# A decoder layer in fp32 on one core: the stacked keys of cross-attention as 96 and 128 whole rows, the mask's row by a transfer of its own

### What is the reference?

```
q = (x @ q_w + q_b).reshape(b, n, h, d)              # h = 16 heads, d = 16
kv = (context @ kv_w + kv_b).reshape(b, s, 2, h, d)  # s = 361
attn = jnp.einsum('bnhd,bshd->bhns', q, k) * scale
attn = jnp.where(context_mask[:, None, None, :], -jnp.inf, attn)
attn = jax.nn.softmax(attn, axis=-1)
out = jnp.einsum('bhns,bshd->bnhd', attn, v).reshape(b, n, c)
return out @ proj_w + proj_b
```

### What does the change do?

A half of the keys now lies in DRAM as 128 whole rows without a gap, in two buffers taken in turn (`n % 2`), without the mask's row. `keys_out` writes 128 rows of 1086 numbers in one run, `stack_keys` reads 96 rows. The mask is written once as 32 rows of 362 numbers into `mask_f`; a new SP step `load_mask(n)` copies a sequence's row eight times into row 96 of the stack's slot, and `rows(n, 0)` waits for it on a semaphore of its own for each slot.

```diff
             def keys_out(n, t):
-                    sp.dma_start(io["keys"][n, t, :, 0:2 * D2].rearrange("j r a s -> j r (a s)"),
+                    sp.dma_start(io["keys"][n % 2, t].rearrange("r a s -> r (a s)"),
                                  raw(k_parts[:, t]).rearrange("r a s -> r (a s)")).then_inc(k_out[t], 16)
             def stack_keys(n, t):
-                    sp.dma_start(raw(k_stack[0:MASK_ROW + 1, n % 3, J * t:J * t + J, :]),
-                                 io["keys"][n, t].rearrange("j r a s -> (r a) j s")[0:MASK_ROW + 1]).then_inc(k_in[t][n % 3], 16)
+                    sp.dma_start(raw(k_stack[0:STACK, n % 3, J * t:J * t + J, :]),
+                                 io["keys"][n % 2, t].rearrange("(j r) a s -> (r a) j s", j=J)).then_inc(k_in[t][n % 3], 16)
+            def load_mask(n):
+                if live(n):
+                    wait(sp, shifted_ready, 12 * (n - 2))
+                    sp.dma_start(raw(k_stack[MASK_ROW:MASK_ROW + 1, n % 3, :, :]),
+                                 io["mask_f"][n:n + 1, :].unsqueeze(1).to_broadcast([1, PAIRS, SC])).then_inc(mask_in[n % 3], 16)
...
                 load_x1(b + 2)
+                load_mask(b + 1)
                 queries_out(b + 1)
...
-            sp.dma_start(io["keys"][:, :, :, 2 * D2, 0, :].rearrange("n t j s -> n (t j) s"),
-                         mask_f.unsqueeze(1).to_broadcast([B, PAIRS, SC])).then_inc(mask_out, 16)
+            sp.dma_start(io["mask_f"], mask_f).then_inc(mask_out, 16)
...
                         pe.wait_ge(q_in[n % 3], 32 * (n // 3) + 32)
+                        pe.wait_ge(mask_in[n % 3], 16 * (n // 3) + 16)
...
-                            ("keys", (B, 2, PAIRS // 2, 2 * D2 + 1, 3, S2 + S2 % 2)), ("queries", (2, 2, PR, 3, S)),
+                            ("mask_f", (B, S2 + S2 % 2)), ("keys", (2, 2, PR, 3, S2 + S2 % 2)), ("queries", (2, 2, PR, 3, S)),
```

More of the change, by code:

```diff
@@ L498, in cross_attention @@
         x2_out = [sem(f"b_x2_out{p}") for p in range(2)]
-        q_in, max_in = ([sem(f"b_{n}{s}") for s in range(3)] for n in ("q_in", "max_in"))
+        mask_in, q_in, max_in = ([sem(f"b_{n}{s}") for s in range(3)] for n in ("mask_in", "q_in", "max_in"))
         k_in = [[sem(f"b_k_in{t}{s}") for s in range(3)] for t in range(2)]
```

### What does the profiler show before the change?

How to read it: one execution, slowest core, us unless ns; L and a number is a source line. 1 busy time by engine, 2 the same in 40 slices (tenths; PEclk the granted TensorE clock), 3 DMA queues, 4 the chain that set the end, 5 groups by cost and what they waited for, 6 DMA issues and landing times. The chain is left out here.

```text
span 2978.9 us, 29946 instructions
## 1 busy us (share of the span) xinstructions
PE 1475.2 (50%) x9898; PEld 1245.8 (42%) x9899; DVE 904.5 (30%) x2329; ACT 761.3 (26%) x2291; POOL 413.5 (14%) x352
## 2 busy tenths in 40 slices
PE   7999982223344333333434323333334333247998
PEld 7999981222333232332323322222333333235776
DVE  7898873101221111111211111111221111123443
ACT  7878751011121111111211111111121111111221
POOL 3454441000000000000000000000000000012222
PEclk9999995556665656556565566566665656668999
DMA  3222222122212111112212111112212111103100
GB/s 98 51 59 56 51 58 73 58 61 69 66 59 68 52 62 52 61 52 71 69 58 66 52 61 52 61 53 70 67 58 69 52 61 52 46 20 130 31 28 21
DMA packets 148414, 175.70 MB, mean 59 GB/s; under 512 B 75134, under 2 KB 129893, under 8 KB 147782
## 3 DMA queue, kind: packets, MB, share of 16 engines
q1 hardware_dynamic: 140982, 159.12, 17.6%
q0 software_dynamic: 3968, 7.63, 0.8%
q10 hardware_dynamic: 3344, 7.43, 0.7%
HBM read 115.51 MB, written 58.93 MB: 59 GB/s over the span
## 5 line engine op out<-in xcount | busy, mean ns | idle before, releaser
L758 PE MATMUL b_bank<-b_k_stack,b_q_stack 97*100 97x362 f32 x512 | 221.8, 472 | 1287.0 <-DVE b_neg_max L1028 665.8
L758 PEld LDWEIGHTS b_bank<-b_k_stack,b_q_stack 97*100 97x100 f32 x512 | 118.2, 244 | 1306.7 <-DVE b_neg_max L1028 675.6
L863 ACT ACTIVATE b_probs<-b_bank 120x400 f32<-120x400 f32 (+1 forms) x384 | 187.6, 503 | 1386.0 <-PE b_bank L769 1377.9
L1028 DVE TENSOR_REDUCE b_neg_max<-b_bank 100x1 f32<-100x361 f32 x512 | 248.4, 525 | 684.7 <-PE b_bank L758 677.6
L649 POOL TENSOR_TENSOR b_c_lo<-b_c_T,b_c_hi 128x724 fp32r<-128x724 f32 x32 | 55.4, 1732 | 1553.3 <-ACT b_c_hi L928 1553.3
L1034 DVE RECIPROCAL b_inv_sums<-b_sums 64x25 f32<-64x25 f32 x32 | 9.8, 306 | 679.3 <-DMA b_sums<-b_o_raw 679.3
L769 PE MATMUL b_bank<-b_q_stack,b_k_stack 99*120 99x200 f32 (+1 forms) x768 | 211.9, 371 | 5.8 <-DMA b_q_stack<-b_max_lo 2.8
L769 PEld LDWEIGHTS b_bank<-b_q_stack,b_k_stack 99*120 99x120 f32 (+1 forms) x768 | 183.9, 269 | 33.9 <-issue 15.3
L285 ACT ACTIVATE a_probs<-a_scores,a_neg_max 100x100 f32<-100x100 f32 x512 | 186.2, 370 | 3.9 <-DVE a_share L377 2.3
L1233 PE MATMUL c_bank<-gate_up,c_x_T 128*128 x512 | 159.8, 466 | 0.6 <-ACT c_x_T L1283 0.6
L790 PE MATMUL b_bank<-b_wp,gate_up 128*100 128x256 f32 x256 | 113.0, 619 | 88.8 <-POOL gate_up L655 88.4
(11 more groups left out here) (180 smaller groups left out, 2938.8 us busy)
## 6 DMA issues: line engine op xcount, KB each, us to landing
b_k_stack<-keys SPq DMA_DIRECT2D x64, 548.7 KB
keys<-b_k_parts SPq DMA_DIRECT2D x64, 543.0 KB
a_shareT<-shares SPq DMA_DIRECT2D x128, 100.0 KB, 3.0
b_c_T<-in_ctxT SPq DMA_DIRECT2D x32, 362.0 KB, 9.3
gate_up<-in_gate_up SPq DMA_DIRECT2D x15, 704.0 KB, 10.5
queries<-b_q_parts SPq DMA_DIRECT2D x32, 300.0 KB, 8.9
b_q_stack<-queries SPq DMA_DIRECT2D x64, 150.0 KB, 5.2
gate_up<-inverses SPq DMA_DIRECT2D x32, 200.0 KB
```

The source lines that it names most:

```text
L758: pe.matmul(stream_ps[t % 3][0:S, 0:SC], q_stack[0:MASK_ROW + 1, n % 3, t // 2, t % 2, :], k_stack[0:MASK_ROW + 1, n % 3, t // 2, :], star ...
L863: act.activation(probs[0:w, j, r % 2, :], exp_ps[e % 2][0:w, 0:4 * S], ACT.Exp).then_inc(exp_done, 1)
L1028: dve.tensor_reduce(neg_max[:, t:t + 1], stream_ps[t % 3][0:S, 0:S2], AX_X, ALU.max, negate=True).then_inc(max_done, 1)
```

### How long did it take before?

| | us |
|---|---|
| median of 3 runs (2974.76 to 2979.64) | 2976.13 |
| the profiled execution, its own time | 2980.73 |
| its span, first to last instruction | 2978.9 |
| PE busy in the span | 1475.2 (50%) |
| DVE, ACT, POOL busy | 904.5, 761.3, 413.5 |

### Did it help?

Run time went down by 48.3%.

| | before | changed |
|---|---|---|
| median, us | 2977.89 (2974.76 to 2985.73, 4 runs) | 1537.73 (1533.55 to 1549.41, 4 runs) |
| the profiled execution, its own time | 2980.73 | 1536.17 |
| its span | 2978.9 | 1534.3 |
| mean granted clock | 0.696 | 0.923 |

The ratio is 0.5168, interval 0.5138 to 0.5198.

A forecast was written before the change was run, and what follows sets the result against it. One DMA engine carrying the 97-row stack read was taken as the bound; 2980.7 - 1304 (29 periods at 45.0 us less) - 137 (ahead of the first reciprocal) = 1540 us, forecast range 1470 to 1610 (chance 0.58).

The forecast's parts named there:

- The period: One position of cross-attention, reciprocal to reciprocal: 21.9 us after the change, between 19.9 and 27.1, over 29 periods.
- the stretch ahead of the first reciprocal: From 497.4 to 678.4 us, where PE waits for the same transfers: 137 us go, some 2 us of waits left.
- The stack's read: Read of stacked keys, 96 rows instead of 97: all 16 DMA engines instead of one, 3.3 us for two halves, not 55.1.
- the sums' issue: SP's issue of the softmax sums' transfer, no longer held by the queue: 0.54 us instead of 23.88.
- the second keys' issue: SP's issue of the write of the keys' second half: from 2.37 us to some 0.5.
- The landing of the stack: Stacked keys' arrival: 3.3 us for two halves; landing later than some 5 us after issue would show the prediction wrong.
- The round trip ... is 12.0: Softmax sums' way from reciprocal over inverses and POOL's scaling to PE's projection: 12.0 us, against 10.0 bare and 15.8 before.
- The round trip as what the projection waits for in the period: In every period PE's projection waits for the scaled softmax sums, 12.0 us after the reciprocal, rather than for PE's own work.
- PE's mix at the fast clock ... fits under it: PE's work from reciprocal to projection at 2.4 GHz takes 10.9 us, less than the 12.0 us of the sums' trip.
- The rival of the slow clock: PE's mix runs at 1.2 GHz and PE bounds the period at 27.1 us: 1690 us in all; chance 0.22.
- The mask's row: Added transfer at each position, hidden behind the sums' issue: costs nothing; without that cover 17 to 59 us.
- The write of the keys: Goes from four DMA engines to all, share 0.27 to about 0.93, no longer holding the engines the inverses come back over.

The follow-up runs named there:

- the read alone: The kernel before, with the stack read as 96 rows and one row by two transfers, the write of the keys unchanged: 1710.2 us, ratio 0.5748.
- the 95 rows: The changed kernel with the stack read as 95 rows and one row by two transfers: 1570.52 us, ratio 0.5279.
- the best version: The changed kernel with GpSimd scaling ahead of the context's low half, inverses back ahead of stacked queries, mask's transfer between the stacked keys' halves: 1469.32 us, ratio 0.4936.
- four versions that scale first: Changed kernel, GpSimd scaling ahead of context's low half: alone 1506.76 us; plus inverses back before stacked queries 1482.24; plus mask moved 1469.32; plus expert-weight fetch moved 1470.91.

### Why the prediction came out as it did

The time, 1537.73, is 2 us from the forecast, and the mechanism that carries nearly all of it is shown: the 97-row read on one engine, with SP held behind it (the read alone, and the 95 rows). But the closeness of the total flatters the working. The period was 22.27 us instead of 21.9 (29 x 0.37 = 11 us more), the stretch ahead of the first reciprocal gave 145 instead of 137, and the tail 6 instead of none: three errors that cancel to some 4 us. So the hit of the number is luck in part.

- **The stack's read, the sums' issue, the second keys' issue.** Right: a share of 0.96 while the stack is read, 0.59 us for the sums (0.54 forecast), 0.48 for the keys (some 0.5).
- **The landing of the stack.** 5.3 us in the median for one half, not 3.3 for two. It crossed the mark that the prediction set for itself (5 us), with no effect on the end: PE waits for no half of the stack, and the sums go out 869.46 - 851.71 = 17.8 us after the reciprocal (19 forecast), 5.7 us ahead of the next, for which DVE does not wait. The mark was drawn too tight, since this landing has slack.
- **"The round trip ... is 12.0."** Right in size: reciprocal to projection takes 12.4 us on average. The DMA share of 0.65 over the stage is that of the estimate (60%).
- **The round trip as what the projection waits for in the period.** This step failed in part. In the 29 periods PE waits for POOL 14 times, 0.85 us a period on average, and longer in sum for DVE's maxima, 2.0 us a period; taking the trip away altogether gives 24 to 26 us. It is waited for at practically every position only where the keys are still written over four engines (the read alone: 30 waits, 133.1 us).
- **"PE's mix at the fast clock ... fits under it."** True where nothing disturbs it (10.0 us in the best version), but in the changed kernel the clock falls within many positions: 1.00, then 0.77 and 0.50 behind a gap of 1.31 us, and the projection's 8 matmuls take 3.65 us there, against 1.97 at another position of the best version. The prediction looked for the cause of a slow clock in the old standstill; what is left comes from a place that it did not look at, DVE beside GpSimd (below). The rival of the slow clock is thus in the result in part, over the stage 0.91.
- **The mask's row: "I take nothing."** Wrong. The term should have been 23 to 28 us, within the 17 to 59 that the prediction kept as its price without cover. The cover named was SP's time behind the sums' issue. What it overlooked is that the issue, of 0.65 us, puts off the queries' write behind it, and that the inverses' trip, one of the two things that set the period, then comes 0.4 us later. How the one leads to the other stays open; it is not by the stacked queries, whose issue did not move.
- **The write of the keys.** Right in direction, with no price of its own in the sum. Widening it is worth some 275 us alone (8.9 us a period). After the read is mended the changed kernel is 173 us faster (1710.2 - 1537.7), and the inverses come back 4.6 us sooner; the way of the mask's row differs there too.

### What carries over to other kernels?

When the large stall went, the next period here was set by several things within a microsecond of each other; price each small step that is added by what is queued behind it, not by its own time. An order of instructions that was harmless under a 67 us period (a small transfer ahead of a gating one, a long GpSimd instruction beside a short one of VectorE) is worth looking at again at 22 us: three moves gave another 4.4%. Leave a transfer out first, then move it: the pair of runs tells whether the bytes cost or the place.

### What had not been expected of the hardware

**A VectorE instruction of 0.23 us takes 1.77 us beside GpSimd.** L1016 starts at 857.73 and ends at 859.50, GpSimd's L655 runs from 857.74 to 859.47; in 21 of 32 positions of the changed kernel it is like that, and in none once GpSimd's order is changed (230/1761/1779 ns against 231/232/233). In the trace of the kernel before the same instruction took 0.230 to 0.237 us each time; in the period shown there it starts at 1420.97 and GpSimd's at 1422.28, so they don't meet. The Trainium skill, "SBUF — State Buffer", section "SBUF: two separate sides", says that VectorE, in a two-port mode or with two inputs in SBUF, and GpSimd have one pair of ports in common, which the one that starts first holds for its whole instruction while the other is blocked. The trace agrees on the blocking, and shows that a tiny instruction then pays for the length of the large one. It shows neither the mode of L1016 nor the order: by the records L1016 starts some 0.01 us ahead of L655 at all 21 positions, and is the one held up. A start of L655 a little later does no harm: at three positions of the kernel before it came 0.12 to 0.31 us behind, and L1016 took 0.23 us.

**The price of that was more than the wait.** With the long instances gone, PE's waits summed to the same, and the time still fell by 29 us, since the granted clock over the stage rose from 0.91 to 0.96. The four versions that scale first are at 0.95 to 0.97; the changed kernel and its versions with the old order and the same transfers of the keys are at 0.89 to 0.93, the one without any round trip included. That the short gap behind DVE is what lowers the clock fits these rows and the pieces of the period shown. Between 560 and 1100 us the granted clock falls 20 times in the changed kernel, 13 of them just behind this gap of 1.3 us; with the scaling first it falls 11 times, five behind a gap of 0.8 us ahead of the scores and six in or behind a wait for POOL of 2.6 to 5.6 us. It is not this gap alone: with 95 rows L1016 is long at only 5 positions and the clock is 0.86, while PE waits 27 times, 37.3 us in all, for the transfer of the maxima's low half. No run changes only the gap, so this cause is argued, not shown.
